# Four-layer kernel with two cross attentions and an alignment: row sums moved from ScalarE to VectorE, copies and value sums rearranged, bounds stated in a pointer chase

## The chip, the cores and the metric

One core of a Trainium2 chip runs the whole kernel as one program. The metric is the device time of one execution in microseconds; the median of three runs is given. A core has TensorE (PE in the rows; PEld is its weight load), VectorE (DVE), ScalarE (ACT), GpSimd (POOL) and SyncE (SP, which here issues DMAs). "POOLq", "ACTq" and "SPq" are the sequencers that feed them.

## The reference

Four layers work on x, 2 batches of 1024 tokens of width 256; each layer adds a cross attention and then a feed-forward part. Three places matter here:

```
# L1 and L3: cross attention of 2048 queries to 154 context rows per batch, 16 heads of 16
scores = einsum('bhqd,bhkd->bhqk', q, k) * scale        # masked
attn   = softmax(scores, axis=-1)
out    = einsum('bhqk,bhkd->bhqd', attn, v) ; x = x + tanh(g) * (out @ Wo + bo)

# L2: alignment of 154 context rows to 1024 tokens per batch (dynamic time warping)
D = pairwise_euclidean(small, large); R = dtw_cost(D)
i, j, valid = backtrack(R)          # a walk from the last cell back to the first
expanded[j] += small[i]
```

## The kernel before

The layers run one after the other, each in blocks that all engines enter together; nothing overlaps across them. The two attentions share `context_attention`; the alignment is `alignment`.

**Attention.** After the projections, `context_attention` handles 64 units in order. Unit n is one tile of 128 queries and four heads (`HG = 4`). Four units that share the heads and differ in the query tile are a set; there are 16 sets. In the text, "unit 2 of a set" has n % 4 == 2. For step n the engines do this, each in the order that a shared list `order` and its own loop give:

- TensorE: `scores(k, n)` puts mask and scores of unit n into one of two pairs of PSUM banks (`ring`), so it first waits until the exponentials of unit n-2 have left that pair. Then `turn(n - 3)` transposes the normalised probabilities of unit n-3 (five transposes) once GpSimd has made them. Every fourth step `sums(t)` multiplies the transposed probabilities of a finished set by the values: four matmuls of 128 rows (`VM`) and four of the 26 remaining context rows of four heads (`VT`), each of 512 columns. Every 16 units comes `results`, the output projection.
- VectorE: `maximum(k, n)` (L1481), `copy(n - 3)` of the transposed unit from PSUM to `PT` (L1494; for the last unit of a set the small `PTT` instead, L1496), then `reciprocals(n - 1)` (L1486).
- ScalarE: four exponentials of unit n (L1527), each of which also accumulates its row sum into `sm`; the large copy of the last unit of a set (`copy_rest`, L1536); and `copy_sums` (L1542).
- GpSimd: two products of exponentials and reciprocals (L1566, L1568), which give `normed`.

**Alignment.** When the cost matrix has been walked, three tables in SBUF tell for each context row and column where the path goes. `chase` follows it through 153 steps: a copy of one column at a position `e` held in a register (L2263), then a load of the next `e` from the table at `e` (L2269 for the first rows, L2271 for the others). Batch 0 is chased by ScalarE and batch 1 by GpSimd, at the same time. VectorE waits for both (`chased`), then makes `members` for batch 0 and for batch 1 (L2416 to L2422); TensorE multiplies 16 tiles, of which the first eight need batch 0 alone, and VectorE adds them to X (L2446).

Elsewhere in the kernel a loaded position has its limits stated at the load:

```python
e = sp.value_load(plan.offset[0:1, 2, bass.ds(t, 1)], min_val=0, max_val=(n_exp - 1) * D)      # L1197
sp.dma_start(w1[:, u], w1_rows[bass.ds(e, D), :].rearrange("(k p) f -> p k f", p=P)).then_inc(w1_in[u], 16)  # L1198
```

Of the kernel before, what the change touches and what calls it, by code (L numbers as in the profile page):

```python
# [7 lines left out]
ALU = mybir.AluOpType  # L8
# [120 lines left out]
def build(nc, a, out):  # L129
# [43 lines left out]
    tail_chased = semaphore("tail_chased")  # L173
    chased = semaphore("chased")
    member_made = semaphore("member_made")
# [57 lines left out]
    pv = semaphore("pv")  # L233
    row_made = semaphore("row_made")
    row_free = semaphore("row_free")
    row_ready = semaphore("row_ready")
# [23 lines left out]
    with ctx:  # L260
# [977 lines left out]
        def context_attention(name, tmp, gate, wq, wk, wv, wo, wqx, wkx, rows, parity, bo, scale, rope=None, mask=None, mask_row=None):  # L1238
# [147 lines left out]
            spare_bank = len(order)  # L1386
            order += [("none", 0)] * (SUM_LAG + 1)
            order.append(("out", NT // HG - 1))
# [4 lines left out]
            with nc.Block() as block:  # L1393
                @block.tensor
                def _(pe):
# [24 lines left out]
                    def turn(n):  # L1420
                        m, quad, i, b, c = place(n)
                        pe.wait_ge(normed, at(normed, n + 1))
                        if n >= 2:
                            before = n - 2
                            if before % HG == HG - 1:
                                pe.wait_ge(rest_copied, at(rest_copied, before // HG + 1))
                            else:
                                pe.wait_ge(turned_copied, at(turned_copied, before - before // HG + 1))
                        if n >= HG and i == 0:
                            pe.wait_ge(tails_copied, at(tails_copied, n // HG))  # L1430
                        for g in range(HG):
                            nc.tensor.transpose(ps[:, 4 + n % 2, g * P:(g + 1) * P], PN[n % 4][:, g * P:(g + 1) * P], ident[:, :])
                        nc.tensor.transpose(ps[0:TR, 6, i * P:(i + 1) * P], PN[n % 4][:, HG * P:HG * L], ident[:, :]).then_inc(turned, 1)

                    def sums(t):
                        m, quad, i, b, c = place(HG * t)
                        pe.wait_ge(turned_copied, at(turned_copied, (HG - 1) * (t + 1)))
                        pe.wait_ge(rest_copied, at(rest_copied, t + 1))
                        pe.wait_ge(tails_copied, at(tails_copied, t + 1))
                        if t >= 1:  # L1440
                            pe.wait_ge(sums_copied, at(sums_copied, t))
                        for last in (False, True):
                            for g in range(HG):
                                h = HG * quad + g
                                lhs, rhs = (VT[:, b, h, :], PTT[t % 2][:, :]) if last else (VM[:, b, h, :], PT[t % 2][:, g, :])
                                ins = nc.tensor.matmul(ps[32 * g:32 * g + 32, 7, :], lhs, rhs, start=not last, stop=last)
                        ins.then_inc(pv, 1)

# [13 lines left out]
                    for k, (kind, n) in enumerate(order):  # L1462
                        if kind == "unit":
                            scores(k, n)
                            done = n
                        elif kind == "none":
                            done += 1
                        else:
                            results(k, n)
                            continue  # L1470
                        if 0 <= done - TURN_LAG < n_units:
                            turn(done - TURN_LAG)
                        t, i = divmod(done - SUM_LAG, HG)
                        if i == HG - 1 and 0 <= t < n_sets:
                            sums(t)

                @block.vector
                def _(dve):
# [5 lines left out]
                    def reciprocals(n):  # L1484
                        dve.wait_ge(probs, at(probs, n + 1))
                        nc.vector.reciprocal(rc[:, n, :], sm[:, n, :]).then_inc(recip_made, 1)  # L1486

                    def copy(n):
                        t, i = divmod(n, HG)
                        dve.wait_ge(turned, at(turned, n + 1))  # L1490
                        if i == 0 and t >= 2:
                            dve.wait_ge(pv, at(pv, t - 1))
                        if i < HG - 1:
                            nc.vector.tensor_copy(PT[t % 2][:, :, i * P:(i + 1) * P], ps[:, 4 + n % 2, :].rearrange("p (g q) -> p g q", g=HG)).then_inc(turned_copied, 1)  # L1494
                        else:
                            nc.vector.tensor_copy(PTT[t % 2][:, :], ps[0:TR, 6, :]).then_inc(tails_copied, 1)  # L1496
# [24 lines left out]
                def _(act):  # L1521
                    def exponentials(k, n):
                        act.wait_ge(max_ready, at(max_ready, n + 1))
                        if n >= 3:
                            act.wait_ge(normed, at(normed, n - 2))
                        for g in range(HG):
                            ins = nc.scalar.activation(EX[n % 3][:, g, :], ps[:, ring(k) + g // 2, g % 2 * L:(g % 2 + 1) * L], ACT.Exp,  # L1527
                                                       bias=nm[:, n, g // 2, g % 2:g % 2 + 1], accum_out=sm[:, n, g:g + 1])
                        ins.then_inc(probs, 1)

                    def copy_rest(t):
                        n = HG * t + HG - 1
# [3 lines left out]
                        nc.scalar.copy(PT[t % 2][:, :, (HG - 1) * P:HG * P], ps[:, 4 + n % 2, :].rearrange("p (g q) -> p g q", g=HG)).then_inc(rest_copied, 1)  # L1536

# [7 lines left out]
                    for k, (kind, n) in enumerate(order):  # L1545
# [7 lines left out]
                        t, i = divmod(done - TURN_LAG, HG)  # L1553
                        if i == HG - 1 and 0 <= t < n_sets:
                            copy_rest(t)
                        t, i = divmod(done - SUM_LAG, HG)
                        if i == HG - 1 and 0 <= t < n_sets:
# [14 lines left out]
                def _(sp):  # L1572
# [6 lines left out]
            advance((scores_made, n_units), (max_ready, n_units), (probs, n_units), (recip_made, n_units), (normed, n_units), (turned, n_units),  # L1579
                    (turned_copied, (HG - 1) * n_sets), (rest_copied, n_sets), (tails_copied, n_sets), (pv, n_sets), (sums_copied, n_sets),  # L1580
                    *((s_, per * n_sets // 2) for s_ in heads_stored[0:2]), (y_out, NT // 2), (x_used, NT))
# [619 lines left out]
        def alignment():  # L2201
# [21 lines left out]
            with ExitStack() as own:  # L2223
# [33 lines left out]
                def chase(eng, copy, b):  # L2257

                    eng.wait_ge(table_made, at(table_made, 1))
                    copy(HC[:, b, L - 1:L], column[:, S:S + 1])  # L2260
                    e = eng.value_load(to_column[2][32 * b + TAIL - 1:32 * b + TAIL, S:S + 1])
                    for l in reversed(range(L - 1)):
                        ins = copy(HC[:, b, l:l + 1], column[:, bass.ds(e, 1)])  # L2263
                        if l == P:
                            ins.then_inc(tail_chased, 1)
                        if l == P - 1:
                            eng.wait_ge(table_made, at(table_made, 2 + b))
                        if l >= P:
                            e = eng.value_load(to_column[2][32 * b + l - P:32 * b + l - P + 1, bass.ds(e, 1)])  # L2269
                        elif l:  # L2270
                            e = eng.value_load(to_column[b][l:l + 1, bass.ds(e, 1)])  # L2271
                    ins.then_inc(chased, 1)

                with nc.Block() as block:
# [96 lines left out]
                    def _(dve):  # L2371
# [77 lines left out]
                    def _(pool):  # L2449
# [29 lines left out]
                        *((x, 16 * 4) for x in dist_stored), *((x, 32) for x in skewed), *((x, 32) for x in signs_stored), (path_in, 16 * (3 + 6)),  # L2479
                        (signs_by_row[0], 16 * 8), (signs_by_row[1], 16 * 4), (sign_made, NSTEP // 8 + 1), (table_made, 3), (tail_chased, 2), (chased, 2), (member_made, 3),  # L2480
                        (column_in, 16), (tail_cleared, 1), (row_free, 3 + NSTEP), (row_made, NSTEP), (x_used, NT))
# [46 lines left out]
```

## Time and profile before

| what | us |
|---|---|
| median of 3 runs | 2689.17 (2687.63 to 2689.19) |
| the profiled execution, its own time | 2683.54 |
| its span | 2681.8 |
| TensorE busy | 1924.2 (72%) |
| VectorE busy | 1143.6 (43%) |
| ScalarE busy | 819.2 (31%) |
| GpSimd busy | 741.8 (28%) |

Shares of the span are means over eight layers with different limits. L1's attention loop lies at 669 to 845 us, the chases of the alignment at 1714 to 1840 us, L3's attention loop at 2279 to 2455 us. A row of a timeline gives start, busy time, engine, line, what is written and read, and in brackets how long the engine was idle before and what ended that.

### The profile page before, as it was taken

The numbers are of one execution on the slowest core, as the hardware profiler recorded it, in microseconds if no ns is written. First come the engines' busy times: TensorE is split into PE (matmuls) and PEld (weight loads), VectorE is DVE, ScalarE is ACT, GpSimd is POOL, SyncE is SP. The second block draws the span as 40 slices with busy tenths as digits, with TensorE's granted clock in tenths as the row PEclk, the third lists the DMA queues.
The fourth block names the chain that finished last, engine by engine and source line by source line (L and its number), as shares of the span: only waits on it lengthen the run. The fifth ranks groups of instructions, "written<-read, shape, count | busy, mean of one in ns | idle before, by whom it ended". The sixth has DMA issues, their size and how long they took to land. (4 is left out here: it accounts for less than half of the span.)

```text
span 2681.8 us, 40085 instructions
## 1 busy us (share of the span) xinstructions
PE 1924.2 (72%) x12493; PEld 1394.2 (52%) x12493; DVE 1143.6 (43%) x3226; ACT 819.2 (31%) x2452; POOL 741.8 (28%) x1401
## 2 busy tenths in 40 slices
PE   4975899948996789998348440003599985997796
PEld 3324799944443435555347310003599973444696
DVE  3575111134565587774542469603311114565111
ACT  2531111100674347774101121121011111774132
POOL 0120222211552004443014167521122221552121
PEclk8996899978898889998569775556699996898698
DMA  4012899950000132220237431001699961001595
GB/s 150 24 40 79 312 331 324 328 177 1 11 14 10 64 101 59 64 64 9 79 124 269 141 53 23 15 6 38 226 347 323 324 224 56 11 13 48 210 344 196
DMA packets 246771, 350.65 MB, mean 131 GB/s; under 512 B 35063, under 2 KB 198296, under 8 KB 245813
## 3 DMA queue, kind: packets, MB, share of 16 engines
q1 hardware_dynamic: 227509, 311.25, 35.4%
q0 software_dynamic: 18784, 36.08, 4.0%
q10 hardware_dynamic: 320, 1.44, 0.3%
q8 instruction: 72, 1.18, 0.2%
q14 instruction: 86, 0.70, 0.1%
HBM read 290.25 MB, written 47.22 MB: 126 GB/s over the span
## 5 line engine op out<-in xcount | busy, mean ns | idle before, releaser
L1071 PEld LDWEIGHTS banks<-e_xt,w 128*128 128x128 f32 x3488 | 415.7, 195 | 7.2 <-issue 1.2
L1071 PE MATMUL banks<-e_xt,w 128*128 128x128 f32 x3488 | 416.1, 278 | 1.0 <-DMA w<-in_L_ffn_w_dram 1.0
L1084 PE MATMUL banks<-w,XN 128*128 128x256 f32 x1744 | 397.3, 380 | 0.0
L1084 PEld LDWEIGHTS banks<-w,XN 128*128 128x128 f32 x1744 | 322.8, 190 | 39.3
L1123 ACT ACTIVATE XN<-banks 128x512 f32<-128x512 f32 x180 | 107.5, 597 | 654.8 <-PE banks L1071 654.8
L1044 POOL DMA_INDIRECT expert_results<-XN,dest x121 | 119.6, 989 | 587.5 <-DVE XN L1162 480.6
L1040 POOL DMA_INDIRECT XN<-expert_rows,source x121 | 117.7, 973 | 387.8 <-POOLq L767 218.7
L1911 DVE TENSOR_REDUCE s_part_max<-banks 128x1 f32<-128x512 f32 (+1 forms) x320 | 189.5, 633 | 58.6 <-PE banks L1845 58.2
L2337 PE MATMUL banks<-t_CRP,XT 128*128 128x256 bf16 x48 | 9.2, 321 | 270.5 <-DVE XT L2422 270.5
L1149 DVE COPY e_xt<-banks 128x128 f32<-128x128 f32 x194 | 47.3, 286 | 350.6 <-PE banks L1062 350.6
L1942 ACT ACTIVATE s_PT<-banks 128x512 f32<-128x512 f32 (+3 forms) x384 | 172.9, 492 | 70.0 <-PE banks L1869 62.8
L1162 DVE COPY XN<-banks 128x256 f32<-128x256 f32 x102 | 43.3, 425 | 268.4 <-PE banks L1084 268.4
L424 PE MATMUL banks<-ident,XN 128*128 128x128 f32 x256 | 45.2, 359 | 151.6 <-DVE XN L394 151.6
L2337 PEld LDWEIGHTS banks<-t_CRP,XT 128*128 128x128 bf16 x48 | 5.5, 115 | 272.7 <-issue 271.3
L1842 PE MATMUL banks<-s_KS,s_QS 96*128 96x512 bf16 (+3 forms) x384 | 122.5, 340 | 11.7 <-PEq L1666 11.7
L1866 PE MATMUL banks<-s_QS,s_KS 99*128 99x512 bf16 (+3 forms) x384 | 123.3, 333 | 0.6 <-DMA s_QS<-s_turned 0.3
L424 PEld LDWEIGHTS banks<-ident,XN 128*128 128x128 f32 x256 | 43.1, 194 | 154.5 <-DVE XN L394 154.4
L1527 ACT ACTIVATE a3EX<-banks,a3nm 128x154 f32<-128x154 f32 x256 | 96.3, 390 | 40.7 <-DVE a3nm L1481 38.7
L1527 ACT ACTIVATE a1EX<-banks,a1nm 128x154 f32<-128x154 f32 x256 | 96.3, 390 | 40.7 <-DVE a1nm L1481 38.6
L1566 POOL TENSOR_TENSOR a1PN<-a1EX,a1rc 128x512 f32<-128x512 f32 x64 | 66.7, 1042 | 118.0 <-DVE a1rc L1486 118.0
L1566 POOL TENSOR_TENSOR a3PN<-a3EX,a3rc 128x512 f32<-128x512 f32 x64 | 66.7, 1042 | 98.1 <-DVE a3rc L1486 98.1
L1062 PE MATMUL banks<-ident,XN 128*128 128x128 f32 x242 | 49.5, 288 | 59.2 <-DMA XN<-expert_rows,source 59.2
(426 smaller groups left out, 3519.4 us busy)
## 6 DMA issues: line engine op xcount, KB each, us to landing
w<-in_L_ffn_w_dram SPq DMA_DIRECT2D x156, 1024.0 KB, 7.6
w<-in_L_ffn_W_dram SPq DMA_DIRECT2D x38, 1024.0 KB, 8.8
w<-in_L_ffn_w_dram SPq DMA_DIRECT2D x48, 512.0 KB, 4.6
expert_rows<-XN SPq DMA_DIRECT2D x5, 2048.0 KB, 8.1
XN<-expert_results SPq DMA_DIRECT2D x16, 512.0 KB, 6.6
XT<-expert_results SPq DMA_DIRECT2D x12, 512.0 KB, 8.4
s_QS<-q_parts SPq DMA_DIRECT2D x96, 64.0 KB, 2.7
s_KS<-k_parts SPq DMA_DIRECT2D x96, 64.0 KB, 2.8
```

Of the source, the lines that this page charges most:

```text
L424: ins = nc.tensor.transpose(ps[:, c2 % 4, k * D + j * P:k * D + (j + 1) * P], dst[:, 2 * c2 + j, k * P:(k + 1) * P], ident[:, :])
L1040: nc.gpsimd.indirect_dma_start(xr[:, t % 4, :], None, put, bass.IndirectOffsetOnAxis(ap=plan.source[:, t:t + 1], axis=0)).then_inc(x_in[t ...
L1044: nc.gpsimd.indirect_dma_start(result, bass.IndirectOffsetOnAxis(ap=plan.dest[:, t:t + 1], axis=0), y[:, t % 2, :], None).then_inc(y_store ...
L1071: ins = nc.tensor.matmul(ps[:, H_OUT + par * 2 + f // 4, f % 4 * P:(f % 4 + 1) * P], w1[:, u, k, f * P:(f + 1) * P], xt[:, par, k, :], sta ...
L1084: ins = nc.tensor.matmul(ps[:, Y_OUT[par], 0:D], hT[:, par, f, :], w2[:, u, f, :], start=(f == 0), stop=(f == fc - 1))
L1123: ins = nc.scalar.activation(hT[:, par, 4 * n:4 * n + 4, :].rearrange("p f q -> p (f q)"), ps[:, H_OUT + par * 2 + n, :], func)
L1527: ins = nc.scalar.activation(EX[n % 3][:, g, :], ps[:, ring(k) + g // 2, g % 2 * L:(g % 2 + 1) * L], ACT.Exp, bias=nm[:, n, g // 2, g % 2: ...
L1566: nc.gpsimd.tensor_tensor(PN[n % 4][:, 0:HG * P].rearrange("p (g l) -> p g l", g=HG), EX[n % 3][:, :, 0:P], rc[:, n, :].unsqueeze(2).broad ...
L1842: ins = nc.tensor.matmul(ps[:, BY_QUERY + m % 3, col:col + n], q[0:STACK, b * S + j * P:b * S + (j + 1) * P], k[0:STACK, b * S + k0:b * S ...
L1866: ins = nc.tensor.matmul(bank[:, 0:(q1 - q0) * P], KS[h % 3][0:STACK + 3, b * S + t * P:b * S + (t + 1) * P], QS[h % 3][0:STACK + 3, b * S ...
L1911: nc.vector.tensor_reduce(part_max[:, to:to + 12 * (nb - 1) + 1:12], ps[:, BY_QUERY + m % 3, 0:n].rearrange("p (c n) -> p c n", c=nb), AX_ ...
L1942: nc.scalar.activation(PT[b][:, to, :][:, ::order, :], ps[:, BY_KEY + (u * n2 + i) % 3, 0:(q1 - q0) * P].rearrange("p (c q) -> p c q", q=P ...
```

## The change

In the attentions the exponentials no longer accumulate; VectorE sums their rows with one reduction per unit, waits for it and takes the reciprocals. ScalarE copies units 1 and 3 of a set, VectorE units 0 and 2 (and the small copy as before). `sums` is split into the four `VM` matmuls, in step n % 4 == 0, and the four `VT` matmuls one step later. In the alignment every loaded position is given bounds 0 to S (1024), and VectorE waits for each chase ahead of its own batch's members.

```diff
-            order += [("none", 0)] * (SUM_LAG + 1)
+            order += [("none", 0)] * (SUM_LAG + 2)
...
-                            if before % HG == HG - 1:
-                                pe.wait_ge(rest_copied, at(rest_copied, before // HG + 1))
+                            if before % 2:
+                                pe.wait_ge(rest_copied, at(rest_copied, before // 2 + 1))
...
-                    def sums(t):
+                    def sums(t, last):
                         m, quad, i, b, c = place(HG * t)
+                        if last:
+                            pe.wait_ge(tails_copied, at(tails_copied, t + 1))
+                        else:
+                            pe.wait_ge(turned_copied, at(turned_copied, HG // 2 * (t + 1)))
+                            pe.wait_ge(rest_copied, at(rest_copied, HG // 2 * (t + 1)))
+                            if t >= 1:
+                                pe.wait_ge(sums_copied, at(sums_copied, t))
...
+                        for last in (False, True):
+                            t, i = divmod(done - SUM_LAG - last, HG)
+                            if i == HG - 1 and 0 <= t < n_sets:
+                                sums(t, last)
...
                     def reciprocals(n):
                         dve.wait_ge(probs, at(probs, n + 1))
+                        nc.vector.tensor_reduce(sm[:, n, :], EX[n % 3][:, :, :], AX_X, ALU.add).then_inc(row_summed, 1)
+                        dve.wait_ge(row_summed, at(row_summed, n + 1))
                         nc.vector.reciprocal(rc[:, n, :], sm[:, n, :]).then_inc(recip_made, 1)
...
-                        if i < HG - 1:
+                        if i % 2 == 0:
                             nc.vector.tensor_copy(PT[t % 2][:, :, i * P:(i + 1) * P], ps[:, 4 + n % 2, :].rearrange("p (g q) -> p g q", g=HG)).then_inc(turned_copied, 1)
-                        else:
+                        elif i == HG - 1:
...
-                                                       bias=nm[:, n, g // 2, g % 2:g % 2 + 1], accum_out=sm[:, n, g:g + 1])
+                                                       bias=nm[:, n, g // 2, g % 2:g % 2 + 1])
...
-                        if i == HG - 1 and 0 <= t < n_sets:
-                            copy_rest(t)
-                        t, i = divmod(done - SUM_LAG, HG)
+                        if i % 2 and 0 <= t < n_sets:
+                            copy_rest(done - TURN_LAG)
+                        t, i = divmod(done - SUM_LAG - 1, HG)
...
+                    def entry(table, l, col):
+
+                        return eng.value_load(table[l:l + 1, col]).with_bounds(min_val=0, max_val=S)
...
-                            e = eng.value_load(to_column[b][l:l + 1, bass.ds(e, 1)])
-                    ins.then_inc(chased, 1)
+                            e = entry(to_column[b], l, bass.ds(e, 1))
+                    ins.then_inc(chased[b], 1)
...
-                        dve.wait_ge(chased, at(chased, 2))
                         for b in range(B):
+                            dve.wait_ge(chased[b], at(chased[b], 1))
                             members(b, (0, P), HC[:, b, 0:P], path[:, b * S:(b + 1) * S], True)
```

## Rows read from the trace of the kernel before

**Rows 1.** Busy time of each engine, clock, DMA share and GB/s in three stretches

```profile
680.00:690.00 10.00, 10.00 (x38) 5.83 (x38) 5.39 (x10) 5.25 (x25) 4.39 (x7) 0.50 0.00 1
720.00:800.00 80.00, 78.73 (x525) 40.34 (x525) 51.80 (x107) 60.04 (x279) 45.10 (x65) 1.00 0.06 15
1714.00:1840.00 126.00, 0.00 (x0) 0.00 (x0) 17.35 (x19) 29.27 (x153) 37.82 (x153) 0.50 0.01 4
```

**Rows 2.** Timeline of TensorE, one set of L1's attention (start, busy, what)

```profile
742.43 1.07 PE L1446 MATMUL banks<-a1PT,a1VM 128*32 128x512 f32 x8
744.29 0.43 PE L1412 MATMUL banks<-a1mrow,a1ones_b 128*128 128x308 bf16 x2
745.37 0.66 PE L1432 MATMUL banks<-ident,a1PN 128*128 128x128 f32 x4
745.97 0.42 PE L1412 MATMUL banks<-a1mrow,a1ones_b 128*128 128x308 bf16 x2
...
747.97 0.44 PE L1412 MATMUL banks<-a1mrow,a1ones_b 128*128 128x308 bf16 x2 [0.16 <-ACT a1EX L1527]
...
751.42 1.06 PE L1446 MATMUL banks<-a1PT,a1VM 128*32 128x512 f32 x8
```

**Rows 3.** Timeline of VectorE in the same set

```profile
745.49 0.80 DVE L1481 TENSOR_REDUCE a1nm<-banks 128x4 f32<-128x616 f32 x1 [2.16 <-PE banks L1416]
746.20 0.68 DVE L1494 COPY a1PT<-banks 128x512 f32<-128x512 f32 x1
746.80 0.17 DVE L1486 RECIPROCAL a1rc<-a1sm 128x4 f32<-128x4 f32 x1
```

**Rows 4.** Timeline of ScalarE in the same set

```profile
746.32 0.39 ACT L1527 ACTIVATE a1EX<-banks,a1nm 128x154 f32<-128x154 f32 x1 [1.31 <-DVE a1nm L1481]
746.61 0.19 ACT L1527 ACTIVATION_READ_ACCUMULATOR a1EX<-banks,a1nm 128x1 f32 x1
```

**Rows 5.** Timeline of GpSimd in the same set

```profile
747.05 1.04 POOL L1566 TENSOR_TENSOR a1PN<-a1EX,a1rc 128x512 f32<-128x512 f32 x1 [2.26 <-DVE a1rc L1486]
748.04 0.39 POOL L1568 TENSOR_TENSOR a1PN<-a1EX,a1rc 128x104 f32<-128x104 f32 x1
```

**Rows 6.** Groups of VectorE instructions, by shape: count, busy us, mean ns

```profile
L839 DVE TENSOR_REDUCE r_m<-r_pr 128x16 f32<-128x128 f32 x3 | 1.1, 366 | 0.1
```

**Rows 7.** Timeline of VectorE: the last table, and the end of the chases

```profile
1722.44 2.29 DVE L2411 TENSOR_TENSOR_SCAN t_CD<-t_CD 128x1024 int32<-128x1024 f32 x1
...
1839.96 0.29 DVE L2416 TENSOR_TENSOR t_CD<-t_CD,ident 128x128 f32<-128x128 f32 x1 [98.15 <-POOL t_CD L2263]
1840.28 0.29 DVE L2418 TENSOR_REDUCE t_CD<-t_CD 128x1 f32<-128x128 f32 x1
...
1843.72 0.29 DVE L2416 TENSOR_TENSOR t_CD<-t_CD,ident 128x128 f32<-128x128 f32 x1
...
1847.48 6.36 DVE L2446 SCALAR_TENSOR_TENSOR X<-banks,tg,X 128x256 f32<-128x256 f32 x16
```

**Rows 8.** Timelines of the last chase copies, GpSimd's and ScalarE's

```profile
1839.67 0.19 POOL L2263 COPY t_CD<-XT 128x1 f32 x1 [0.61 <-issue]
...
1833.37 0.19 ACT L2263 COPY t_CD<-XT 128x1 f32 x1 [0.57 <-issue]
```

**Rows 9.** Sequencer instructions by line: count, min/median/max ns, first and last start

```profile
L2263 POOLq FUSED_REGOPS  x306: 46/104/188, 1714.3 to 1839.5; - x153
L2263 POOLq SEQ_ASSERT  x153: 18/18/32, 1714.5 to 1839.5; - x153
...
L2271 POOLq TENSOR_LOAD <-t_CD x127: 282/295/483, 1735.5 to 1839.0; - x127
...
L1197 SPq FUSED_REGOPS  x217: 46/152/188, 277.6 to 2628.7; - x109
L1197 SPq SEQ_ASSERT  x121: 18/18/37, 277.8 to 2628.9; - x121
...
L1198 SPq FUSED_REGOPS  x121: 37/42/48, 277.9 to 2628.9; - x121
```

More of the change, by code:

```diff
@@ L173, in build @@
     tail_chased = semaphore("tail_chased")
-    chased = semaphore("chased")
+    chased = [semaphore(f"chased{i}") for i in range(2)]
     member_made = semaphore("member_made")
@@ L234, in build @@
     row_made = semaphore("row_made")
+    row_summed = semaphore("row_summed")
     row_free = semaphore("row_free")
@@ L1424, in turn @@
                             before = n - 2
-                            if before % HG == HG - 1:
-                                pe.wait_ge(rest_copied, at(rest_copied, before // HG + 1))
+                            if before % 2:
+                                pe.wait_ge(rest_copied, at(rest_copied, before // 2 + 1))
                             else:
-                                pe.wait_ge(turned_copied, at(turned_copied, before - before // HG + 1))
+                                pe.wait_ge(turned_copied, at(turned_copied, before // 2 + 1))
                         if n >= HG and i == 0:
@@ L1433, in turn @@
                         nc.tensor.transpose(ps[0:TR, 6, i * P:(i + 1) * P], PN[n % 4][:, HG * P:HG * L], ident[:, :]).then_inc(turned, 1)
-                    def sums(t):
+                    def sums(t, last):
                         m, quad, i, b, c = place(HG * t)
[L1437 to L1447, printed above, removed]
+                        if last:
[5 more added lines that the diff above has]
+                                pe.wait_ge(sums_copied, at(sums_copied, t))
+                        for g in range(HG):
+                            h = HG * quad + g
+                            lhs, rhs = (VT[:, b, h, :], PTT[t % 2][:, :]) if last else (VM[:, b, h, :], PT[t % 2][:, g, :])
+                            ins = nc.tensor.matmul(ps[32 * g:32 * g + 32, 7, :], lhs, rhs, start=not last, stop=last)
+                        if last:
+                            ins.then_inc(pv, 1)
                     def results(k, m):
@@ L1527, in exponentials, with copy_rest @@
                             ins = nc.scalar.activation(EX[n % 3][:, g, :], ps[:, ring(k) + g // 2, g % 2 * L:(g % 2 + 1) * L], ACT.Exp,
-                                                       bias=nm[:, n, g // 2, g % 2:g % 2 + 1], accum_out=sm[:, n, g:g + 1])
+                                                       bias=nm[:, n, g // 2, g % 2:g % 2 + 1])
                         ins.then_inc(probs, 1)
-                    def copy_rest(t):
-                        n = HG * t + HG - 1
+                    def copy_rest(n):
+                        t, i = divmod(n, HG)
                         act.wait_ge(turned, at(turned, n + 1))
@@ L1535, in copy_rest @@
                             act.wait_ge(pv, at(pv, t - 1))
-                        nc.scalar.copy(PT[t % 2][:, :, (HG - 1) * P:HG * P], ps[:, 4 + n % 2, :].rearrange("p (g q) -> p g q", g=HG)).then_inc(rest_copied, 1)
+                        nc.scalar.copy(PT[t % 2][:, :, i * P:(i + 1) * P], ps[:, 4 + n % 2, :].rearrange("p (g q) -> p g q", g=HG)).then_inc(rest_copied, 1)
                     def copy_sums(t):
@@ L1553, in _ @@
                         t, i = divmod(done - TURN_LAG, HG)
-                        if i == HG - 1 and 0 <= t < n_sets:
-                            copy_rest(t)
-                        t, i = divmod(done - SUM_LAG, HG)
+                        if i % 2 and 0 <= t < n_sets:
+                            copy_rest(done - TURN_LAG)
+                        t, i = divmod(done - SUM_LAG - 1, HG)
                         if i == HG - 1 and 0 <= t < n_sets:
@@ L2257, in chase @@
                 def chase(eng, copy, b):
+                    def entry(table, l, col):
+                        return eng.value_load(table[l:l + 1, col]).with_bounds(min_val=0, max_val=S)
                     eng.wait_ge(table_made, at(table_made, 1))
                     copy(HC[:, b, L - 1:L], column[:, S:S + 1])
-                    e = eng.value_load(to_column[2][32 * b + TAIL - 1:32 * b + TAIL, S:S + 1])
+                    e = entry(to_column[2], 32 * b + TAIL - 1, slice(S, S + 1))
                     for l in reversed(range(L - 1)):
@@ L2479, in alignment @@
                         *((x, 16 * 4) for x in dist_stored), *((x, 32) for x in skewed), *((x, 32) for x in signs_stored), (path_in, 16 * (3 + 6)),
-                        (signs_by_row[0], 16 * 8), (signs_by_row[1], 16 * 4), (sign_made, NSTEP // 8 + 1), (table_made, 3), (tail_chased, 2), (chased, 2), (member_made, 3),
+                        (signs_by_row[0], 16 * 8), (signs_by_row[1], 16 * 4), (sign_made, NSTEP // 8 + 1), (table_made, 3), (tail_chased, 2), *((x, 1) for x in chased), (member_made, 3),
                         (column_in, 16), (tail_cleared, 1), (row_free, 3 + NSTEP), (row_made, NSTEP), (x_used, NT))
```

5 lines of the change are left out of this document (2 added, 3 removed).

## The prediction

> **What bounds the kernel now.** The layers do not overlap, so each place that the change touches is its own sum. I first asked which engine is busy in each stretch (busy time by stretch), then read one engine's timeline after the other.
>
> *Attention loops.* In 80 us of L1's loop TensorE is busy 78.73, ScalarE 60.04, VectorE 51.80 [rows 1]. The timeline of TensorE shows how a set of four units runs [rows 2]: scores take 1.08 us (744.29 to 745.37), the turn 0.60 (to 745.97), so a step is 1.68. Sums start at 742.43 and the next step at 744.29, which is 1.86, and with the 0.09 ahead of them 1.95. Four steps and the sums make 8.67; the period is 751.42 - 742.43 = 8.99. The missing 0.32 is the one wait of the set: the step after 745.97 starts at 747.97 rather than 747.65, behind ScalarE's exponentials. So TensorE bounds the loop and the exponentials take 0.32 of 8.99. This wait is all that lighter exponentials can give back in a set: 14 sets run at full clock, two attentions, 0.32 x 28 = 9 us at most. The first eight units (two sets) run at half clock with TensorE busy 10.00 of 10 us [rows 1]; nothing there can be gained.
>
> *Alignment.* From 1714 to 1840 us TensorE is idle, and ScalarE and GpSimd make 153 copies each [rows 1]. The last GpSimd copy ends at 1839.86, ScalarE's last at 1833.56 [rows 8]; VectorE, idle for 98 us, starts 0.10 behind GpSimd's [rows 7]. So GpSimd's chase is on the path, step by step, and then members of batch 0 (1839.96 to 1843.72), members of batch 1, and the additions at 1847.48, in series.
>
> **The change, part 1: the attentions.** Removed from ScalarE: 256 accumulator reads per attention; each starts 0.29 behind its exponential [rows 4], so without them four exponentials take about 1.2 us rather than 1.6. ScalarE gets one more large copy per set. It is not the bound either way (60 of 80 us).
>
> Added to VectorE: one reduction of 128 x 616 f32 from SBUF per unit. No row has that one. The same shape from PSUM takes 0.80 [rows 3]; from SBUF, 128 elements to one output take 0.29 [rows 7] and to 16 outputs 0.37 [rows 6]. The step from 128 to 616 elements at the slope between 0.29 and 0.80 gives 0.80 again, and four outputs 0.01 more: I take 0.81, with 0.70 and 0.87 as ends (PSUM's start cost gone, or the 16-output cost added). The wait on its own semaphore adds 0.03, as from the product at 1839.96 (0.29 long) to the reduction at 1840.28 [rows 7]: 0.84.
>
> The Trainium skill (VectorE: DVE Perf Modes, Rules for kernel authors) says of a reduction on a hot path to expect the plain rate and to consider restructuring. That speaks against this part; the sum above already has it at 0.81, so it would not be other by that rule.
>
> VectorE then does per set: four maxima at 0.71 pitch, three copies at 0.60 [rows 3], four reductions at 0.84, four reciprocals at about 0.10 pitch (0.17 long, and the copy's end overlaps its successor by 0.08 also): 8.40. TensorE does 4 x 1.68 plus two half sums. A half is 0.98 if the gaps around the sums are shared out, 1.07 if each half has its own; I take 1.07: 8.86. Neither sum alone is over 8.99. But they meet in a loop, and that is what decides:
>
> - The maximum of unit 2 starts. VectorE then does its 0.71, the copy 0.60, the reduction of unit 1 at 0.84; the reciprocal starts GpSimd 0.25 later [rows 3, 5]; GpSimd takes 0.99 + 0.39 [rows 5] and about 0.08 to be seen (as from reciprocal's end 746.97 to 747.05): 3.86.
> - Only now can TensorE turn unit 1, which it does in the next set's step 0: 0.60 and the first half of sums 1.07: 1.67.
> - Step 1: 1.68 + 1.07 = 2.75. Step 2's scores are seen by VectorE 1.20 behind its start (744.29 to 745.49) [rows 2, 3], and the maximum of unit 2 starts.
>
> Sum: 3.86 + 1.67 + 2.75 + 1.20 = 9.48 per set, against 8.99: **+0.49**. Before, the same loop was 3.02 + 0.60 + 1.95 + 1.68 + 1.20 = 8.45 and hidden under 8.99; the reduction ahead of the reciprocal adds 0.84 to it and the split sums 0.19. The 0.32 wait on exponentials goes, but the turn's wait on GpSimd takes its place. 14 sets: 6.9 us. At the end nothing covers the last unit: 0.84 more, 0.4 less for accumulators, 0.2 for the split: +0.6. Per attention 7.5, **both +15 us**. Ends: with 0.70 and shared gaps the loop is 9.19 (+7 us for both), with 0.87 and a reciprocal of 0.17 9.61 where copies delay it too (+19).
>
> **Part 2: the chase.** A step of GpSimd is 0.19 + 0.61 = 0.80, one of ScalarE 0.19 + 0.57 = 0.76 [rows 8]. Its sequencer work [rows 9]: the load 0.295, FUSED_REGOPS twice (0.152 and 0.046 at L2263; the median 104 is half way), SEQ_ASSERT at L2263, and at L2271 SEQ_ASSERT and another FUSED_REGOPS, of 0.018 and 0.046 there as well. Together 0.575. With the issue of the copy these are seven items, so 0.80 - 0.575 = 0.225 is seven gaps of 0.032. At L1197, where limits stand at the load, there is one FUSED_REGOPS of 0.152 and one SEQ_ASSERT per load, and at L1198, where that value takes a slice, only FUSED_REGOPS of 37 to 48 ns and no assert [rows 9]. So a slice by a bounded value has no check, and the check is what the chase pays twice a step. `with_bounds` sits behind the load and need not bring L1197's own check: both SEQ_ASSERTs go, 2 x (0.018 + 0.032) = 0.10. The 0.152 instruction always stands between a load and an assert. If it computes the check, it goes too: 0.184 more, **0.283 per step**, step 0.52. If 0.152 is what any first instruction behind a load takes, then only an instruction of 0.046 goes: 0.18 per step. If it stays altogether: 0.10. I take 0.283, since 152 ns is the same number on GpSimd and SyncE while the load ahead of it varies; the others stay in the range. 153 steps: **-43 us** (27.5; 15.3).
>
> Does something else hold a faster chase? The last table is made at 1724.73 [rows 7]; the chase needs it behind 26 steps, at 1714.3 + 26 x 0.52 = 1727.8. Close, but no wait.
>
> **Part 3: two semaphores.** ScalarE ends some 5 to 6 us ahead of GpSimd, before (6.3) and after. Members of batch 0 take 3.76 (1839.96 to 1843.72) [rows 7] and now lie under GpSimd's last steps: **-3.8**. TensorE's first eight tiles start earlier too; the 16 additions, 6.36 in all, still follow members of batch 1. If the clock is low for the tiles behind them this gives 1 us back.
>
> **Sum.** +15 - 43 - 4 = -32. On the profiled execution 2683.5 - 32 = 2651.5; the median of the runs is 5.6 above that execution, so **2657**.
>
> **Rivals.**
> - *A: the 0.152 stays with whatever follows the load.* -27.5 - 4 + 15 = -16.5: 2673. For it: it always follows a load. Against: it always precedes an assert too, and is constant.
> - *B: only the asserts go*: -15.3 - 4 + 15 = -4: 2685, not to be told from no change (2 per thousand, 5.4 us).
> - *C, the other side: bounds behind the load take no check away*, as L1197 still has one. Then +15 - 4 = +11: 2700. It decides from a saving under 0.07 per step (11 / 153).
> - *D: the attention gains.* If VectorE's reduction overlaps more than its own rows show, the loop falls under TensorE's 8.86 and each set gains 0.13: -4 rather than +15: 2638. It needs a reduction of 0.2 us; no row is near.
> - *E: the clock.* In L1's loop it is 0.50 at 680 to 690 us, ahead of the first sums, and 1.00 from 720 on [rows 1]; that the sums raise it is an assumption. With sums in halves it may rise a set later: at half clock VectorE makes 10 instructions in 10 us [rows 1], three a unit, so a unit takes about 3 us rather than 1.68, and a set some 6 us more, twice: 2669. The Trainium skill (TensorE: Matmul & The Clock Gate, What's actually happening) has activity release a clock that is throttled by default; the trace agrees as far as these two stretches show it, and by that rule a thinner burst could come out as E does.
>
> The Trainium skill (SBUF — State Buffer, Who interferes with whom) says that on trn2 a tensor_reduce never blocks GpSimd; no row here has the two side by side from SBUF. If they excluded each other the loop would be up to 0.8 longer in a set, +22 us; I count this in E's share.
>
> **Chances.** Forecast 0.50, A 0.20, B 0.09, C 0.06, D 0.04, E with the port 0.11. The forecast's own range is 2649 to 2662 (both ends of part 1). With A and E: 2648 to 2679, outside of which stay B, C and D, 0.19. Faster: forecast, A, D and E, and a little of B: 0.86; same 0.08; slower 0.06.
>
> **What would show it.** In the changed trace: L1481's starts 9.5 apart over four units rather than 9.0; TensorE's turn (L1432) waiting on POOL L1568, and no longer its masks on L1527; reductions of 0.8 us; VectorE busy some 88 to 90% of the loop. In the chase no SEQ_ASSERT, one copy per 0.52 us (0.62: A; 0.70: B), and L2416 of batch 0 ahead of GpSimd's last copy. I am wrong if the attention loop is not longer, or if the step of the chase is over 0.6.

## The result, and the profile after

The changed kernel takes 2653.19 us (median of 4 runs, 2650.14 to 2655.18) against 2689.18 before (4 runs, 2687.63 to 2694.70): a ratio of 0.9862, 95% interval 0.9844 to 0.9879, which is 32 to 42 us less. Predicted were 2657, in 2648 to 2679. The profiled execution took 2655.18, the longest of the four; the one of before, at 2683.54, was shorter than every timed run of it, so the two profiles differ by 28.4 us where the medians differ by 36.

Busy time by stretch in the kernel after, columns as in [rows 1]. The loop starts 4 us later here and the chases end sooner, so only the stretch 720 to 800 is the same as there:

```profile
674.00:684.00 10.00, 9.79 (x33) 4.04 (x32) 6.82 (x12) 4.92 (x16) 3.23 (x5) 0.50 0.00 0
684.00:694.00 10.00, 10.00 (x38) 5.78 (x37) 7.01 (x12) 4.81 (x15) 4.84 (x8) 0.50 0.00 0
720.00:800.00 80.00, 75.86 (x494) 37.74 (x492) 67.34 (x124) 48.71 (x147) 42.19 (x62) 1.00 0.06 14
1724.00:1805.00 81.00, 0.79 (x4) 0.58 (x5) 20.64 (x22) 29.28 (x153) 40.07 (x152) 0.50 0.02 5
```

In L1's loop TensorE falls from 78.73 of 80 us to 75.86, ScalarE from 60 to 49, and VectorE rises from 52 to 67: the loop runs slower. The two chases of 153 steps now fit in 81 us rather than 126.

One maximum per unit marks the loop. These are the maxima (L1481 before) of both attentions, and the copies of the chase, in the kernel after: count, shortest, median and longest ns, first and last start.

```profile
L1485 DVE TENSOR_REDUCE a1nm<-banks x64: 766/799/801, 674.5 to 839.9; 128x4 f32<-128x616 f32 x64
L1485 DVE TENSOR_REDUCE a3nm<-banks x64: 766/798/800, 2244.8 to 2410.1; 128x4 f32<-128x616 f32 x64
...
L2273 POOL COPY t_CD<-XT x153: 178/184/2206, 1724.1 to 1805.2; 128x1 f32 x153
```

The same rows before give 670.3 to 828.1, 2280.6 to 2438.8, and 1714.7 to 1839.7 for the chase. So from first to last start L1's loop takes 165.4 us rather than 157.8 and L3's 165.3 rather than 158.2: +7.6 and +7.1. GpSimd's chase takes 81.1 rather than 125.0: -43.9.

How a set of L1's attention runs now, in the order of the predicted loop (timelines of VectorE, GpSimd and TensorE, kernel after; [rows 2, 3, 5] are the same before):

```profile
745.15 0.80 DVE L1485 TENSOR_REDUCE a1nm<-banks 128x4 f32<-128x616 f32 x1
745.86 0.68 DVE L1502 COPY a1PTT<-banks 104x512 f32<-104x512 f32 x1
746.46 0.79 DVE L1490 TENSOR_REDUCE a1sm<-a1EX 128x4 f32<-128x616 f32 x1
747.28 0.18 DVE L1492 RECIPROCAL a1rc<-a1sm 128x4 f32<-128x4 f32 x1
...
747.54 1.04 POOL L1572 TENSOR_TENSOR a1PN<-a1EX,a1rc 128x512 f32<-128x512 f32 x1 [4.95 <-PE banks L1434]
748.53 0.38 POOL L1574 TENSOR_TENSOR a1PN<-a1EX,a1rc 128x104 f32<-128x104 f32 x1
...
748.97 0.66 PE L1433 MATMUL banks<-ident,a1PN 128*128 128x128 f32 x4 [0.52 <-POOL a1PN L1574]
...
749.66 1.07 PE L1448 MATMUL banks<-a1PT,a1VM 128*32 128x512 f32 x8
750.66 0.43 PE L1413 MATMUL banks<-a1mrow,a1ones_b 128*128 128x308 bf16 x2
...
752.44 1.06 PE L1448 MATMUL banks<-a1PTT,a1VT 104*32 104x512 f32 x8
753.44 0.44 PE L1413 MATMUL banks<-a1mrow,a1ones_b 128*128 128x308 bf16 x2
...
754.64 0.80 DVE L1485 TENSOR_REDUCE a1nm<-banks 128x4 f32<-128x616 f32 x1 [0.47 <-PE banks L1417]
```

From the maximum of unit 2 to the turn of unit 1 it is 748.97 - 745.15 = 3.82 (predicted 3.86), on to the next step 1.69 (1.67), to the one after 2.78 (2.75), to the next maximum of unit 2 1.20 (1.20): 9.49 us for the set, where 9.48 was predicted and 8.99 measured before. The turn's bracket names GpSimd's second product. The new reduction takes 0.78 to 0.79, and starts 0.82 ahead of its reciprocal (0.84 predicted).

The sequencer's rows of the chase in the kernel after, which answer to [rows 9]: L2267 is the load, L2273 the copy.

```profile
L2267 POOLq TENSOR_LOAD <-t_CD x153: 283/292/507, 1723.4 to 1804.8; - x153
...
L2267 POOLq FUSED_REGOPS  x152: 46/46/46, 1724.1 to 1804.7; - x152
...
L2273 POOLq FUSED_REGOPS  x153: 46/46/63, 1724.0 to 1805.1; - x153
```

No assert is left, and no FUSED_REGOPS of 152 ns either: the first one behind each load takes 46. And the end of the chases (timeline of VectorE, kernel after; [rows 7] before):

```profile
1800.34 0.29 DVE L2426 TENSOR_TENSOR t_CD<-t_CD,ident 128x128 f32<-128x128 f32 x1 [56.16 <-ACT t_CD L2273]
...
1805.52 0.29 DVE L2426 TENSOR_TENSOR t_CD<-t_CD,ident 128x128 f32<-128x128 f32 x1 [1.45 <-POOL t_CD L2273]
...
1809.28 6.36 DVE L2456 SCALAR_TENSOR_TENSOR X<-banks,tg,X 128x256 f32<-128x256 f32 x16
```

Batch 0's members start behind ScalarE's chase and are done ahead of GpSimd's. From batch 1's first instruction to the start of the additions it is 3.76, and the additions take 6.36 as before.

The parts add up to +7.6 + 7.1 - 43.9 - 3.8 = -33 us. The two profiles differ by 28 because the stretches that the change does not touch sum to +4.5: 4.2 longer ahead of L1's first maximum, 2.4 shorter from L1's last maximum to the chase, 2.4 longer behind the chase, 0.3 longer behind L3's last maximum. They scatter: from GpSimd's last copy to L3's first maximum the profiles of the kernels with the split wait give 435.7 to 440.0 us (439.4 in the changed one). No profile shows where the medians' -36 lies.

### The profile page after: what moved, and what is told of

The parts are those of the page before. It is cut to its first block and busy times, and to the rows that moved or that the text cites. A ratio compares the mean times of both kernels' runs of the same rounds, so it can differ in the third digit from the quotient of the medians.

```text
span 2653.4 us, 38816 instructions
## 1 busy us (share of the span) xinstructions
PE 1937.3 (73%) x12493; PEld 1396.1 (53%) x12493; DVE 1219.8 (46%) x3322; ACT 787.5 (30%) x1972; POOL 743.9 (28%) x1401
## 5 line engine op out<-in xcount | busy, mean ns | idle before, releaser
L1533 ACT ACTIVATE a1EX<-banks,a1nm 128x154 f32<-128x154 f32 x256 | 78.7, 391 | 68.4 <-DVE a1nm L1485 68.4
L1533 ACT ACTIVATE a3EX<-banks,a3nm 128x154 f32<-128x154 f32 x256 | 78.6, 391 | 67.8 <-DVE a3nm L1485 67.8
```

## The experiments

**Each part alone.** `chase_alone` has the alignment of after and the attentions of before; `attn_alone` the reverse.

The edit of `chase_alone` takes the attention part of the diff back, that of `attn_alone` the alignment part; of each the lines that matter most, against the changed kernel:

```diff
-                            t, i = divmod(done - SUM_LAG - last, HG)
...
+                        t, i = divmod(done - SUM_LAG, HG)
...
-                        nc.vector.tensor_reduce(sm[:, n, :], EX[n % 3][:, :, :], AX_X, ALU.add).then_inc(row_summed, 1)
-                        dve.wait_ge(row_summed, at(row_summed, n + 1))
...
-                                                       bias=nm[:, n, g // 2, g % 2:g % 2 + 1])
+                                                       bias=nm[:, n, g // 2, g % 2:g % 2 + 1], accum_out=sm[:, n, g:g + 1])
```

```diff
-                            e = entry(to_column[b], l, bass.ds(e, 1))
-                    ins.then_inc(chased[b], 1)
+                            e = eng.value_load(to_column[b][l:l + 1, bass.ds(e, 1)])
+                    ins.then_inc(chased, 1)
...
+                        dve.wait_ge(chased, at(chased, 2))
                         for b in range(B):
-                            dve.wait_ge(chased[b], at(chased[b], 1))
```

> The alignment as changed, the attentions as before. My theory (attention costs, chase gives): the attention loops go back to 9.0 us per set of four units, the chase stays at some 0.5 us per step; the kernel takes about 47 us less than before, near 2642, and some 15 less than the changed one (2653). Rival (the whole gain beyond the chase came from the attentions): it is slower than the changed kernel.

> The attentions as changed, the alignment as before. My theory: 9.5 us per set, and the kernel 13 to 17 us slower than before, near 2704. Rival (the attention change is neutral and what the profile shows longer in it is given back elsewhere): within 5 us of 2689.

Measured: `chase_alone` 2641.39 us (ratio to before 0.9818, 0.9799 to 0.9838), `attn_alone` 2704.93 (1.0059, 1.0036 to 1.0082). The maxima of `chase_alone`, then of `attn_alone`:

```profile
L1482 DVE TENSOR_REDUCE a1nm<-banks x64: 799/800/800, 672.5 to 831.1; 128x4 f32<-128x616 f32 x64
```

```profile
L1485 DVE TENSOR_REDUCE a1nm<-banks x64: 768/799/801, 674.9 to 840.0; 128x4 f32<-128x616 f32 x64
```

158.6 and 165.1 us. The change in the attentions costs 16 us by itself, and the change in the alignment gives 47. Together they would make -31.5, and the changed kernel has -36.0, so the medians add up only within 5 us. In the profiles each part keeps its size beside the other: L1's loop is 165.1 and 165.4 us with and without the old chase, the chase 81 us with either attention. The rivals (attention neutral, or the source of the gain) are out: the changed kernel is 12 us slower than the half of it that works.

The attention part costs 16 us by the medians of `attn_alone` and before, 12 by those of the changed kernel and `chase_alone`, and 15 by the loops. The difference is shown in part. From L1's last maximum to the first of GpSimd's 153 copies, the six profiles with loops of 164 us or more take 883.5 to 885.0 us, and all others 886.6 or more. So the layers between give back about 2.5 us of what L1 loses; what in them does it is open.

**What of the attention costs: the reduction.**

```diff
-                        nc.vector.tensor_reduce(sm[:, n, :], EX[n % 3][:, :, :], AX_X, ALU.add).then_inc(row_summed, 1)
-                        dve.wait_ge(row_summed, at(row_summed, n + 1))
...
-                                                       bias=nm[:, n, g // 2, g % 2:g % 2 + 1])
+                                                       bias=nm[:, n, g // 2, g % 2:g % 2 + 1], accum_out=sm[:, n, g:g + 1])
```

> The changed kernel with ScalarE's accumulators in place of VectorE's row sums; split sums and shared copies stay. My theory (the reduction ahead of the reciprocal lengthens the loop through GpSimd, so taking it out frees it): the loop through GpSimd is 8.6 and hidden, TensorE's 8.9 with the 0.3 us wait on the exponentials is left: 9.2 us per set, some 9 us less than the changed kernel. Rival (the split sums and shared copies are what costs): it stays at 9.5 per set.

Measured: 2647.56 us, 5.6 less than the changed kernel where 9 was expected. L1's maxima in `accum_back`:

```profile
L1485 DVE TENSOR_REDUCE a1nm<-banks x64: 799/800/802, 672.7 to 834.4; 128x4 f32<-128x616 f32 x64
```

Who TensorE waited for from 730 to 800 us, in `accum_back` (us in total, times, longest):

```profile
PE banks L1413 <- ACT a1EX L1531: 1.1, 7, 0.2
```

and from 720 to 800 in the changed kernel:

```profile
PE banks L1433 <- POOL a1PN L1574: 4.1, 8, 0.5
```

A set takes 9.24 in it (9.2 expected), against 9.50: without the reduction the wait for GpSimd is gone and the old one for ScalarE's exponentials is back. The loops are 161.7 and 161.4 us, 3.7 and 3.9 less than in the changed kernel and 3.9 and 3.2 more than before. So taking the reduction out gives back about half of what a loop lost, and the split sums with the shared copies keep the other half. The split is what does it: where TensorE waits for nothing, its set takes 8.90 with the split (`turn_later`) and 8.66 without (`all_on_scalar`, both below), and 8.90 with the wait of 0.32 for the exponentials makes 9.22, where 9.24 was measured. The shared copies by themselves were not run.

**Is the split then a loss in the changed kernel too?**

```diff
-                            t, i = divmod(done - SUM_LAG - last, HG)
+                            t, i = divmod(done - SUM_LAG, HG)
...
-                        t, i = divmod(done - SUM_LAG - 1, HG)
+                        t, i = divmod(done - SUM_LAG, HG)
```

> The changed kernel with the sums in one piece again, in one step; VectorE's row sums and the shared copies stay. My theory (a loop through the turn and VectorE): maximum of unit 2 to turn of unit 1 3.85, turn and whole sums 2.56, scores 1.20, and then VectorE's own step of 2.23 for unit 1, because TensorE's step is now the shorter: 9.8 us per set, 11 us more than the changed kernel in all. Rival (splitting costs its extra gaps only): 0.2 less per set than the changed one, 9.3.

Measured: 2655.82 us. A set without results takes 9.77 (9.8 expected), but the kernel lost 2.6, not 11. Timeline of VectorE, `sums_whole`:

```profile
745.44 0.77 DVE L1485 TENSOR_REDUCE a1nm<-banks 128x4 f32<-128x616 f32 x1
...
747.64 0.77 DVE L1485 TENSOR_REDUCE a1nm<-banks 128x4 f32<-128x616 f32 x1
748.32 0.79 DVE L1490 TENSOR_REDUCE a1sm<-a1EX 128x4 f32<-128x616 f32 x1
...
750.79 0.80 DVE L1485 TENSOR_REDUCE a1nm<-banks 128x4 f32<-128x616 f32 x1 [1.47 <-PE banks L1417]
```

VectorE, not TensorE, sets three steps of 2.2 us and then waits 1.47 for scores that stand behind the sums in one piece: the mechanism was right, and the split helps a little as long as the reduction is there. The expected total was wrong twice over: 0.27 in 14 sets of two attentions is 7.6 and not 11, and the three sets of a loop that hold the output projection take 12.68 against 13.04 with the split, so the loops are only 1.5 and 2.0 longer (166.9 and 167.3).

**Open the loop.**

```diff
-            TURN_LAG, SUM_LAG = 3, 5
+            TURN_LAG, SUM_LAG = 4, 6
```

> The changed kernel with the turn of a unit one step later (lags 4 and 6 in place of 3 and 5), so that GpSimd's products are no longer waited for. My theory (the turn's wait on GpSimd closes the loop of 9.5): the set falls to TensorE's own 8.9, and the kernel to some 13 us under the changed one, about 2640. Rival (VectorE itself is full, or a wait on copies takes over): the set stays at 9.5 and the drain adds 2 us.

Measured: 2641.28 us (0.9829, 0.9807 to 0.9852), 12 less than the changed kernel. Busy time from 720 to 800 us in `turn_later`, columns as in [rows 1]:

```profile
720.00:800.00 80.00, 80.00 (x525) 40.13 (x523) 71.36 (x133) 52.09 (x157) 44.75 (x66) 1.00 0.07 16
```

A set takes 8.90 and TensorE waits for nothing. VectorE, at 71 of 80 us, was not the bound at 67: the changed kernel's loop was a latency, which one step more of lag hides. The lag has a price at the end: the first addition of the last output projection comes 17.6 us behind the last maximum rather than 16.8, in both attentions. And what it buys is only the old speed. The loops take 157.9 and 158.0 us, as before the change (157.8 and 158.2), and the median is `chase_alone`'s (2641.39): with the latency hidden the attention part is neutral, no gain.

**A shorter way to GpSimd is not enough.** VectorE sums ahead of its copy:

```diff
+                        if 1 <= done <= n_units:
+                            reciprocals(done - 1)
                         if 0 <= done - TURN_LAG < n_units:
                             copy(done - TURN_LAG)
-                        if 1 <= done <= n_units:
-                            reciprocals(done - 1)
```

> The changed kernel with VectorE's row sums and reciprocals ahead of its copy in each step. GpSimd then gets unit 1 some 0.6 us sooner. Simple theory (only the wait for GpSimd counts): 9.50 - 0.60 = 8.9 per set. My theory: the copies move onto the path instead; the turn of unit 0 waits for the small copy of the last unit of the set before, which is now seen 2.36 us behind the maximum of unit 2; turn 0.60, scores 1.08, turn and half sums 1.68, scores 1.08, turn and half sums 1.68, scores seen 1.20: 9.7 per set, 5 us more than the changed kernel.

Measured: 2659.88 us in one run, 9.76 per set (9.7 expected, and 8.9 by the simple theory). Who TensorE waited for from 720 to 800 us in `sum_first`:

```profile
PE banks L1433 <- DVE a1PTT L1502: 6.5, 8, 0.8
```

The turn now waits for the small copy, as expected: the order on VectorE decides which of the two is late.

**What lighter exponentials could give.** `chase_alone` without accumulators. It leaves the row sums out: they are ones, so everything behind them is computed from wrong values.

```diff
+                        nc.vector.memset(sm[:, :, :], 1.0)
...
-                                                       bias=nm[:, n, g // 2, g % 2:g % 2 + 1], accum_out=sm[:, n, g:g + 1])
+                                                       bias=nm[:, n, g // 2, g % 2:g % 2 + 1])
```

> The kernel with the chase change alone, without ScalarE's accumulators and with nothing in their place: the row sums are left out of the softmax (all ones). It bounds what lighter exponentials can give. My theory: the one wait of 0.32 us a set goes and nothing else: 8.7 per set against 9.0, some 8 to 9 us less than the chase change alone. Rival (another wait takes its place): it stays at 9.0.

Measured: 8.66 per set, TensorE without a wait. L1's maxima in `sums_left_out`:

```profile
L1483 DVE TENSOR_REDUCE a1nm<-banks x64: 799/800/801, 670.5 to 823.4; 128x4 f32<-128x616 f32 x64
```

The loops are 152.9 and 153.4 us, 5.3 and 4.9 less than in `chase_alone_5`. In the medians it is 2635.73 against 2640.00, only 4.3. The profiles show where the rest went: from L1's last maximum to the chase it is 891.8 us against 886.9, nearly all of it in L1's feed-forward part, whose input is wrong here; that this is the reason is not shown. So I go by the loops: 5 us an attention is all there was to win, and a reduction in its place had to be hidden whole.

**What the 152 ns are.**

```diff
-                        return eng.value_load(table[l:l + 1, col]).with_bounds(min_val=0, max_val=S)
+                        return eng.value_load(table[l:l + 1, col], min_val=0, max_val=S)
```

> The changed kernel with the limits 0 and S given to the value load itself rather than behind it. My theory (the 152 ns register instruction computes the check, and stands and goes with the assert): one FUSED_REGOPS of 152 ns and one SEQ_ASSERT come back per step, 0.23 us, step near 0.76 on GpSimd, chase about 35 us longer than in the changed kernel. Rival (the 152 ns only follow any load, and the changed kernel's first instruction behind the load hides it): the assert alone, 0.05 per step.

Measured: 2684.15 us in one run. Sequencer rows and GpSimd's copies in `check_at_load`:

```profile
L2267 POOLq FUSED_REGOPS  x305: 46/152/188, 1719.1 to 1836.3; - x153
...
L2267 POOLq SEQ_ASSERT  x153: 18/18/32, 1719.3 to 1836.5; - x153
```

```profile
L2273 POOL COPY t_CD<-XT x153: 178/183/2137, 1719.5 to 1836.7; 128x1 f32 x153
```

117.2 us from first to last copy, 36.1 more than with the bounds behind the load, 0.24 per step (0.23 expected). The 152 ns instruction comes back with the assert, and is the check. One check at the load saves 7.8 us against two at the uses; a bound that brings no check saves the rest. It is a promise, though: nothing then looks at the position.

**The split wait.**

```diff
-                    ins.then_inc(chased[b], 1)
+                    ins.then_inc(chased, 1)
...
+                        dve.wait_ge(chased, at(chased, 2))
                         for b in range(B):
-                            dve.wait_ge(chased[b], at(chased[b], 1))
                             members(b, (0, P), HC[:, b, 0:P], path[:, b * S:(b + 1) * S], True)
```

> The changed kernel with one semaphore for both chases, waited for ahead of both batches' members as before. My theory: members of batch 0 (3.76 us) fall back behind GpSimd's last copy, 3 to 4 us more than the changed kernel. Rival (TensorE's later half of the tiles gives it back anyway, at a low clock): no difference within 1 us from GpSimd's last copy to the last addition.

Measured: 2660.64 us (0.9902, 0.9886 to 0.9917). GpSimd's last copy and VectorE's additions in `wait_both`:

```profile
1802.91 0.18 POOL L2273 COPY t_CD<-XT 128x1 f32 x1 [0.33 <-issue]
...
1806.96 0.29 DVE L2426 TENSOR_TENSOR t_CD<-t_CD,ident 128x128 f32<-128x128 f32 x1
...
1810.72 6.36 DVE L2456 SCALAR_TENSOR_TENSOR X<-banks,tg,X 128x256 f32<-128x256 f32 x16
```

From the last copy's end (1803.09) to the additions' end (1817.08) it is 14.0, against 10.2 in the changed kernel (1805.41 to 1815.64): 3.8, as expected. The medians differ by 7.5 and the profiles by 6.6. The rest is in stretches that the edit does not touch, and why is open: 2.5 in the layers behind (1803.1 to L3's first maximum at 2248.8 is 445.7 us, less 3.8, against 439.4), 2.7 behind L3's last maximum, and 3.1 less ahead of L1's first.

**A version that beats both.** Lags 4 and 6, sums in one piece, all large copies by ScalarE. `chase_alone_5` and `all_on_scalar_5` are `chase_alone` and this version, run again beside each other:

```diff
-            TURN_LAG, SUM_LAG = 3, 5
+            TURN_LAG, SUM_LAG = 4, 6
...
-                            t, i = divmod(done - SUM_LAG - last, HG)
+                            t, i = divmod(done - SUM_LAG, HG)
...
-                        dve.wait_ge(turned, at(turned, n + 1))
...
-                        if i % 2 == 0:
-                            nc.vector.tensor_copy(PT[t % 2][:, :, i * P:(i + 1) * P], ps[:, 4 + n % 2, :].rearrange("p (g q) -> p g q", g=HG)).then_inc(turned_copied, 1)
-                        elif i == HG - 1:
+                        if i == HG - 1:
+                            dve.wait_ge(turned, at(turned, n + 1))
...
-                        if i % 2 and 0 <= t < n_sets:
+                        if 0 <= t < n_sets:
                             copy_rest(done - TURN_LAG)
```

> The changed kernel with the turn one step later, the sums in one piece, and every large copy by ScalarE (VectorE keeps the small ones). By the same reasoning: VectorE's step falls to 0.71 + 0.84 + 0.10 = 1.65 and one of 2.25 per set, ScalarE's is 1.1 + 0.5 and the sums' copy; both are under TensorE's 1.68 and 3.64, the loop through GpSimd is open by one step, and the exponentials are short enough: 8.7 per set against 9.0 before and 9.5 changed, some 23 us less than the changed kernel and 8 less than the chase change alone, about 2633. Rival (ScalarE, now with the copies, delays the exponentials or the turn): 9.0 per set or more.

> The kernel with the chase change alone, measured again beside the next one: 2641, 8 us more than the next if the two loops' difference of 4 us each in the profiles is real, and the same within the spread if it is not.

> Turn one step later, sums in one piece, every large copy by ScalarE, measured again: 2633, the fastest of all kernels here; the rival is that it is level with the chase change alone.

Measured: 2633.82 us (0.9792, 0.9772 to 0.9812), and again 2632.68 (0.9798, 0.9785 to 0.9812; 2629.39 to 2634.09) beside `chase_alone_5` at 2640.00 (0.9821, 0.9805 to 0.9836; 2635.08 to 2642.62). Maxima of `all_on_scalar_5`:

```profile
L1481 DVE TENSOR_REDUCE a1nm<-banks x64: 768/799/801, 669.9 to 824.2; 128x4 f32<-128x616 f32 x64
```

154.3 us, 3.9 less than `chase_alone_5`'s 158.2 (673.8 to 832.0), and 8.66 per set: TensorE's own sum of [rows 2]. The gap of 7.3 us in the medians is what two loops give (3.9 and 3.6). The intervals against before just overlap, the loops in the profiles do not. Against the changed kernel it is 19 us less, where 23 was expected.

## Why the prediction was right, and where it was off

- *TensorE bounds the attention loop; 0.32 of 8.99 is all that lighter exponentials can give.* Shown by `sums_left_out`: 8.66.
- *The reduction costs 0.84 with its wait.* 0.82, of which 0.78 is its own. It was not in the trace before. The slope in the prediction carried nothing: it runs from 0.29 at 128 elements to the 0.80 that the same shape takes from PSUM, so at 616 elements it gives that 0.80 back. What held is that the shape costs nearly the same from SBUF.
- *The loop through the turn is 9.48.* 9.50, each leg within 0.03, and `turn_later` opens it. The sum of VectorE's work (8.40) would have called the change harmless; only the chain from one unit's maximum to the next set's, across VectorE, GpSimd and TensorE, gives the cost.
- *Attentions +15.* 14.7 in the loops; 16 in `attn_alone`'s median, 12 between `chase_alone` and the changed kernel. The prediction made 15 of 14 equal sets (13.7) and a longer end (+1.3 for both). The measured 14.7 has no end in it: in L1, ten plain steps from set to set cost 0.50 each, the three with the output projection 0.58, and the one in which the clock rises 1.08 (0.63 in L3; that one scatters by up to 0.8 between profiles of the same attention). The end gave 0.4 an attention, up to the first addition of the last output projection, where 0.6 was predicted. So the total came out closer than its terms.
- *D, the attention gains.* Out: the loops are longer by 7.6 and 7.1 us.
- *0.283 per step of the chase, 43 us.* 43.9. Rivals A and B fall with the missing 152 ns instruction, C with the missing assert. My argument for it, that 152 ns is the same on two engines, was a guess; `check_at_load` is what shows it.
- *3.8 for the split wait.* 3.8, and the 1 us that a low clock might have taken back was not taken.
- *E, the clock.* It came only in small. The granted clock is 0.50 in the stretches of L1's first units ([rows 1], and 674 to 694 us in the kernel after) and 1.00 from 720 us on. In both traces L1's maxima stand 3.1 us apart from the fourth to the ninth and at full clock's distances from the tenth on, so no set is lost. But before, the clock rises between 694 and 695 us, about 1 us behind the start of the first sums (693.41), and in the kernel after between 700 and 701, some 3 us behind the first half of them (697.24). That fits the 1.08 above; no run separates the two. The Trainium skill (TensorE: Matmul & The Clock Gate, What's actually happening) has activity release a throttled clock. The trace has the clock low first and high later, as that says, but ahead of the first sums TensorE is busy 10.00 of 10 us at 0.50 [rows 1], and there the measurement decides.
- *GpSimd blocked by the reduction.* GpSimd's large product takes 1.041 us on the mean in the kernel after and 1.042 before, and the one at 749.73 takes 1.04 with the reduction at 750.25 beside it. The Trainium skill (SBUF — State Buffer, Who interferes with whom) has a tensor_reduce of trn2 never contend; the trace agrees.

Off were smaller things. VectorE is busy 84% of the stretch 720 to 800 us (67.34 of 80), not 88 to 90: the stretch also holds sets with the output projection, and a plain set alone (745.15 to 754.64) has 8.27 of 9.49, 87%, where the sum of pitches said 8.40. TensorE's own sum is 8.90 with the split, not 8.86. The split adds 0.19 to the loop through GpSimd, as predicted, but without the reduction it lands on TensorE's bound and costs there.

The forecast of 2657 was 4 us high: the sum said -32, the parts measure -33, the medians -36. Part of how close it came is luck. The prediction added 5.6 us for the distance from the profiled execution to the median, and that distance belongs to the one execution: after, the profiled one lies 2.0 above the median. So the forecast for the profiled execution (2651.5) was 3.7 too low, and the one for the median 3.8 too high.

## What to carry to other kernels

An engine at 65% of a loop can still lengthen it: before moving work onto it, follow one item of data through all engines back to where it starts, add the work ahead of the hand-over, and compare that sum with the bounding engine's; if it is longer, a step more of lag can hide it, as here for 0.8 us at each attention's end. In a chain of register loads every instruction of the sequencer is on the path, so look at what each step issues besides the load, here two checks of 0.29 in all in 0.82 us. Stating bounds behind the load removes them, and with them the only look at the position. And test a change that has two parts as two kernels: the gain of one hid the loss of the other.

## What the runs showed that was not expected

An f32 reduction of 128 x 616 takes 0.783 us from SBUF and 0.800 from PSUM. A maximum that follows the reciprocal at once starts 0.10 behind it and hands over after 0.68 rather than 0.71 us, which is where the changed loop's steps of 2.20 come from. With the reduction on VectorE, the split of the value sums, which with the shared copies costs 3.2 to 3.9 us a loop otherwise, turns into a small gain of 1.5 to 2.0.
